# Fillers, an order on VectorE, a residual sum in PSUM and the last stores of a two-layer tower on eight cores

## The chip, the cores and the metric

The kernel runs on the eight cores of one Trainium2 chip. Each core works on its own four images and holds all weights itself; the cores exchange nothing. The time is in device microseconds, and it is that of the slowest core.

## The reference, cut to what matters

For 32 images, 36 patches and one class token each (37 rows of 192 numbers, float32):

```
h = patches @ W_proj + b_proj (class token in front) + positions
h = h + attention0(norm(h))
h = h + mixture0(norm(h))          # 8 experts, two of them weighted, a norm with gamma and beta behind
h = h + attention1(norm(h))        # the part most of the change lies in
h = h + mixture1(norm(h))          # 8 gated experts, two weighted, and a shared one

attention1(x):
  w      = x @ w_qkv, per head
  logits = sum(w*w / norm(w)^2 over the tokens) * temp     # per token
  Pi     = softmax(logits over the tokens)
  dots   = sum(Pi_norm * w*w)
  out    = -(w * Pi) / (1 + dots) @ w_out + b_out
```

`norm` is a layer norm over the 192 numbers of a row.

## The kernel before, in words

Each core has 4 x 37 = 148 rows. They are worked in two pairs of images, p = 0 and p = 1, of 74 rows each; `h[:, p]` is the residual stream of a pair. The program is written out by hand, one straight list of instructions for each engine, and semaphores tie the lists together. So the order on an engine is the order in the code, and an instruction that waits holds up everything behind it on its engine.

`keep_warm(pe, bank, n)` issues n matmuls of zeros (1 x 512, bfloat16; line 405), whose result nobody reads. They are the fillers of the title. The table `WARM` (line 45) says how many stand at each named place.

The places that the change and the prediction speak of, in the order of the program:

- **The start.** TensorE issues the fillers named `patches`, waits for the first half of the patches and projection weights, multiplies 12 records of it (line 906), waits for the second half and multiplies the other 12. A float32 matmul shows as two records.
- **The norms ahead of the second attention.** For a pair: `bn_stats` (line 270), `bn_aggr` (line 274) on VectorE, a power for the reciprocal deviation on GpSimd (line 278), and `normed` on VectorE (line 283), which writes the rows that TensorE turns (line 293). ScalarE copies the turned rows out (line 316), and TensorE multiplies them by `w_qkv` (lines 1016 and 1022). VectorE's `w_sums(p)` and `w_norms(p)` (lines 717 to 726) make the norms of w over the tokens; from them come the selectors for `token_logits(p)` on TensorE (line 1029).
- **The logits and the softmax.** `token_max(p)` (line 734), the exponential on ScalarE (line 530), `token_recip(p)` (line 738), `token_weights(p)` (line 742) and `token_sums(p)` (line 748) give the weights that TensorE spreads over the rows in `weights_spread(p)` (line 1036). VectorE then forms `pi_w2`, `pi_w`, the dots (lines 753 to 773) and `weighted(p)` (line 779), whose halves TensorE takes in `attention_out(p)` (line 1043).
- **The residual and the last norm.** VectorE adds the result in PSUM to `h[:, p]` (line 784), and the norm follows as above. TensorE turns the rows (lines 299 and 301), they are copied out, and the router's matmul (line 1081) follows, with fillers `parts0`, `norm3` and `parts1` between. Then the second mixture begins (line 376).
- **The end.** VectorE adds the mixture to `h` in two column parts (lines 890 and 894). The output leaves in four DMAs: two on SP's queue for pair 0 as soon as that pair's sum is done, two on ScalarE's queue for pair 1 (lines 451 and 558). Each pair of DMAs takes the rows 0 to 63 and 64 to 73.

Of the kernel before, what the change touches and what calls it, by code (L numbers as in the profile page):

```python
# [17 lines left out]
ALU = mybir.AluOpType  # L18
# [4 lines left out]
D = 192  # L23
# [3 lines left out]
RT = 2 * NTOK  # L27
# [10 lines left out]
QJ = 6  # L38
# [6 lines left out]
WARM = {"patches": 8, "norm0": 8, "turn0": 2, "thrice": 4, "turn1": 2, "softmax0": 2, "norm1": 13, "norm2": 9, "turn2": 2, "spread0": 2, "w_norms": 4, "softmax1": 8, "ctx1": 4, "norm3": 4, "parts0": 3, "parts1": 2}  # L45
# [34 lines left out]
def body(nc, a, ctx):  # L80
# [21 lines left out]
    def second(i):  # L102
# [118 lines left out]
    pq_set, pi_done, o_w, o_out, o_done, bo_added, o_added = (sem(n) for n in (  # L221
        "token_weights_set", "token_weights_spread", "w_pi", "ctx1_scaled", "att1_out_done", "bout_added", "att1_added"))
# [6 lines left out]
    R_B, LG_B = 1, (2, 2)  # L229
# [38 lines left out]
    def norm_stats(dve, s, p, src, ready, n):  # L268
        dve.wait_ge(ready, n)
        dve.bn_stats(stats[:, s, p, 0:6], src[:, p, :]).then_inc(st[p], 1)  # L270
# [9 lines left out]
    def normed(dve, k, p):  # L280
        s = SLOT[k]
        dve.wait_ge(rs[p], s + 1)
        dve.tensor_scalar(xn[k][:, p, 0:D], h[:, p], mv[:, s, p, 0:1], rstd[:, s, p:p + 1], ALU.subtract, ALU.mult).then_inc(xns[p], 1)
# [126 lines left out]
    with nc.Block() as block:  # L410
        @block.sync
        def _(sp):
# [74 lines left out]
        def _(act):  # L487
# [51 lines left out]
            parts_turned(act, 0, lambda out, v: act.activation(out, v, ACT.Copy))  # L539

# [15 lines left out]
            act.wait_ge(m_added, NP)  # L556
            for q in ROW_PARTS:
                act.dma_start(a["out"][q, 1], h[q, 1]).then_inc(stored, 16)

        @block.vector  # L560
        def _(dve):
# [16 lines left out]
            for p in range(NP):  # L578
                dve.wait_ge(tok_done, p + 1)
                dve.tensor_tensor(h[:, p], bank(TOK_B[p], RT, D), row["pos"], ALU.add).then_inc(tok_added, 1)  # L580
                if p:
                    dve.wait_ge(eps_set, 2)
                    norm_mean(dve, 0, 0)
                norm_stats(dve, 0, p, h, tok_added, p + 1)
# [57 lines left out]
            norm_stats(dve, 1, 0, h, c_added, 1)  # L642
# [3 lines left out]
            norm_stats(dve, 1, 1, h, c_added, 2)  # L646
# [134 lines left out]
            def attention_added(p):  # L781
                dve.wait_ge(bo_added, p + 1)
                dve.wait_ge(o_done, p + 1)
                dve.tensor_tensor(h[:, p], h[:, p], bank(O_B[p], RT, D), ALU.add).then_inc(o_added, 1)

# [6 lines left out]
            norm_sums(dve, 2, 0, y0, y_acc[0], E0)  # L792
# [4 lines left out]
            norm_stats(dve, 3, 0, h, y_out[0], 1)  # L797
# [8 lines left out]
            norm_sums(dve, 2, 1, y0, y_acc[1], E0)  # L806
            centred(1)
            mixture_added(1)
            norm_sums(dve, 3, 1, h, y_out[1], 1)
            w_sums(0)  # L810
            normed(dve, ATT1, 1)
# [85 lines left out]
        def _(pe):  # L897
# [140 lines left out]

            def attention_out(p):
                for j in range(QJ):  # L1040
                    if j % (QJ // 2) == 0:
                        pe.wait_ge(o_out, 2 * p + j // (QJ // 2) + 1)
                    mm = pe.matmul(bank(O_B[p], RT, D), ctx1[:, p, j], wo[:, j], start=(j == 0), stop=(j == QJ - 1))  # L1043
                mm.then_inc(o_done, 1)
# [23 lines left out]
            pe.wait_ge(wo_in, 16)  # L1068
            attention_out(0)
            pe.wait_ge(w_out, 2)  # L1070
# [5 lines left out]
            for p in range(NP):  # L1076
                turn_parts(pe, p)
                keep_warm(pe, W_B[1], WARM["parts%d" % p])
                pe.wait_ge(parts_out[p], 1)
                for i, q in enumerate((128, 64)):  # L1080
                    mm = pe.matmul(bank(LG_B[1], RT, 10, 10 * p), xp[0:q, i, pair(p)], rw[0:q, i], start=(i == 0), stop=(i == 1))
                if p == 0:
                    keep_warm(pe, W_B[1], WARM["norm3"])
# [113 lines left out]
```

## Time and profile before

| what | value |
| --- | --- |
| time, median of 3 runs | 102.16 us (102.05, 102.16, 102.48) |
| the profiled execution's own time | 103.0 us |
| its span on the slowest core (core 4) | 101.0 us |
| spans of the eight cores | 99.3 to 101.0 us |
| TensorE busy on core 4 | 95.1 us, 94% of the span |
| VectorE, ScalarE, GpSimd busy | 55.1, 23.7, 9.9 us |
| instructions | 1847 |

The span runs from the first to the last instruction of a core; the time has 2.0 us more around it. A busy TensorE includes the fillers: 81 of them, 22.1 us.

### The profile page before, as it was taken

How to read it: one execution, taken by the hardware profiler on the slowest of the kernel's cores; microseconds unless marked ns; L12 is line 12 of the kernel's file. 1: busy time of each engine (PE TensorE's matmuls, PEld its weight loads, DVE VectorE, ACT ScalarE, POOL GpSimd, SP SyncE). 2: the span in 40 equal slices, each digit the busy share in tenths (PEclk: the TensorE clock that was granted, in tenths of full speed). 3: DMA queues.
4: the chain of work that ended last, by engine and by line, in shares of the span. 5: the costliest groups of instructions: out<-in, count | busy, mean ns of one | idle time of the engine just before them, and what ended most of it. 6: DMA issues, size and time to landing. Idle time of an engine off the chain costs nothing.

```text
span 101.0 us, 1847 instructions; the slowest of 8 cores (99.3 to 101.0 us)
## 1 busy us (share of the span) xinstructions
PE 95.1 (94%) x719; PEld 72.6 (72%) x719; DVE 55.1 (55%) x193; ACT 23.7 (23%) x56; POOL 9.9 (10%) x21
## 2 busy tenths in 40 slices
PE   5869999999999999999999999999999999999970
PEld 1157635886738999888883776676459999999940
DVE  5400686277661850669988066886537056879040
ACT  5000016204603666600013151500100160060100
POOL 0000047000053000002422200002200000000000
PEclk9999999999999999999999999999999999999999
DMA  2899999999999999999999710000000072000001
GB/s 51 195 188 292 206 221 245 251 346 259 198 211 346 187 194 248 189 189 220 219 207 257 303 69 0 0 6 0 0 0 3 2 175 101 0 0 0 0 0 45
DMA packets 6714, 14.20 MB, mean 141 GB/s; under 512 B 929, under 2 KB 2984, under 8 KB 6450
## 3 DMA queue, kind: packets, MB, share of 16 engines
q1 hardware_dynamic: 6606, 14.04, 60.3%
q8 instruction: 5, 0.08, 0.4%
q10 hardware_dynamic: 100, 0.06, 0.2%
q14 instruction: 3, 0.02, 0.1%
HBM read 13.97 MB, written 0.12 MB: 140 GB/s over the span
## 4 chain that ended last, share of the span: by engine, by line
PE 87%; DMA 5%; DVE 4%; issue 1%; ACT 0%; SPq 0%
PE banks L405 15%; PE banks L1005 10%; PE banks L328 9%; PE banks L376 9%; PE banks L906 6%; PE banks L383 5%; PE banks L389 5%; DMA w_tok<-in_w_tok 5%; PE banks L1043 4%; PE banks L1036 3%; PE banks L1016 3%; PE banks L396 2%; PE banks L923 2%; PE banks L961 2%; PE banks L943 2%; PE banks L933 2%
## 5 line engine op out<-in xcount | busy, mean ns | idle before, releaser
L405 PE MATMUL banks<-zeros_to_keep_warm 128*1 128x512 bf16 x81 | 22.1, 403 | 1.2 <-DVE zeros_to_keep_warm L562 1.2
L405 PEld LDWEIGHTS banks<-zeros_to_keep_warm 128*1 128x1 bf16 x81 | 5.6, 86 | 9.8 <-issue 2.5
L278 POOL TENSOR_TENSOR rstd<-mean_var,minus_half 74x1 f32<-74x1 f32 x10 | 5.5, 558 | 58.4 <-DVE mean_var L274 58.4
L1005 PE MATMUL banks<-w_ffn_up,hidden 128*74 128x192 f32 x64 | 10.6, 326 | 0.0
L1005 PEld LDWEIGHTS banks<-w_ffn_up,hidden 128*74 128x74 f32 x64 | 9.3, 145 | 1.1
L376 PE MATMUL banks<-turned_parts,w_gate_up_first 128*128 128x148 f32 x72 | 9.8, 293 | 0.0
L376 PEld LDWEIGHTS banks<-turned_parts,w_gate_up_first 128*128 128x128 f32 x72 | 9.2, 190 | 0.2 <-issue 0.2
L328 PE MATMUL banks<-turned,w_ffn_down 96*128 96x148 f32 x64 | 8.5, 290 | 0.0
L328 PEld LDWEIGHTS banks<-turned,w_ffn_down 96*128 96x128 f32 x64 | 8.2, 190 | 0.0
L316 ACT ACTIVATE turned<-banks 96x148 f32<-96x148 f32 (+1 forms) x5 | 1.5, 293 | 25.6 <-PE banks L293 25.6
L906 PE MATMUL banks<-w_tok,shared_by_attentions 128*74 128x192 f32 x24 | 6.2, 440 | 1.1 <-DMA w_tok<-in_w_tok 1.1
L906 PEld LDWEIGHTS banks<-w_tok,shared_by_attentions 128*74 128x74 f32 x24 | 4.8, 206 | 3.1 <-DMA w_tok<-in_w_tok 2.0
L700 DVE SCALAR_TENSOR_TENSOR mixture<-banks,gate_steps,mixture 74x192 f32<-74x192 f32 x14 | 5.8, 412 | 2.1 <-PE banks L1005 1.7
L342 DVE TENSOR_TENSOR hidden<-hidden,gates_spread 128x148 f32<-128x148 f32 (+1 forms) x22 | 5.9, 308 | 1.2 <-DMA gates_spread<-gate_rows 0.9
L846 DVE TENSOR_TENSOR hidden<-hidden,banks 128x444 f32<-128x444 f32 x6 | 3.7, 615 | 4.8 <-ACT hidden L544 4.5
L516 ACT ACTIVATE hidden<-banks,pack 128x148 f32<-128x148 f32 x16 | 5.3, 381 | 3.2 <-PE banks L328 3.2
L544 ACT ACTIVATE hidden<-banks 128x444 f32<-128x444 f32 x6 | 3.2, 541 | 8.2 <-PE banks L383 8.2
L383 PE MATMUL banks<-turned_parts,w_gate_up_last 64*128 64x148 f32 x72 | 5.1, 292 | 0.0
L383 PEld LDWEIGHTS banks<-turned_parts,w_gate_up_last 64*128 64x128 f32 x72 | 4.6, 187 | 0.3 <-issue 0.3
L389 PE MATMUL banks<-hidden,w_ffn_down 128*128 128x148 f32 x36 | 4.8, 292 | 0.0
L389 PEld LDWEIGHTS banks<-hidden,w_ffn_down 128*128 128x128 f32 x36 | 4.6, 190 | 0.2 <-issue 0.2
L1043 PE MATMUL banks<-w_att_out,shared_by_attentions 128*74 128x192 f32 x24 | 4.3, 331 | 0.0
(161 smaller groups left out, 118.2 us busy)
## 6 DMA issues: line engine op xcount, KB each, us to landing
w_gate_up_first<-in_w_gate_up SPq DMA_DIRECT2D x3, 768.0 KB, 16.0
w_gate_up_last<-in_w_gate_up SPq DMA_DIRECT2D x6, 384.0 KB, 19.0
w_ffn_down<-in_w_ffn_down SPq DMA_DIRECT2D x1, 1728.0 KB, 24.9
w_ffn_down<-in_w_ffn_down SPq DMA_DIRECT2D x4, 384.0 KB, 10.1
w_ffn_up<-in_w_ffn_up SPq DMA_DIRECT2D x1, 1536.0 KB, 15.9
gates_spread<-gate_rows SPq DMA_DIRECT2D x1, 666.0 KB, 4.5
w_tok<-in_w_tok SPq DMA_DIRECT2D x2, 288.0 KB, 5.9
w_att_out<-in_w_att_out SPq DMA_DIRECT2D x1, 576.0 KB, 10.3
```

The source lines that it names most:

```text
L278: pool.tensor_tensor(rstd[:, s, p:p + 1], mv[:, s, p, 1:2], mhalf[:], ALU.pow).then_inc(rs[p], 1)
L328: mm = pe.matmul(out, w[:, i], xt[k][:, i, t], start=(i == 0), stop=(i == 1))
L342: dve.tensor_tensor(z[q0:q1, t], z[q0:q1, t], gb[q0:q1, e], ALU.mult).then_inc(zg1, 1)
L376: pe.matmul(hidden1_tile(b, s, k), gu_a[:, BT * b + s, k], xp[:, 0], start=(s == 0), stop=False)
L383: mm = pe.matmul(hidden1_tile(b, s, k), gu_b[half, BT * b + s, k], xp[half, 1], start=False, stop=(s == BT - 1))
L389: mm = pe.matmul(bank(OUT1_B[0], n=NT), dn1[:, t, 0:128], z[:, t], start=(t == 0), stop=(t == T1 - 1))
L405: pe.matmul(bank(b, 1), warm[:, 0:1], warm[:], start=True, stop=True)
L516: act.activation(z[:, t], bank(HID0_B[t // 2 % 3], n=NT, at=NT * (t % 2)), ACT.Gelu, bias=pack[:, K_DB + t:K_DB + t + 1]).then_inc(act0, 1)
L700: dve.scalar_tensor_tensor(y0[:, p], bank(OUT0_B[n % 4], RT, D), pr[:, p, e:e + 1], y0[:, p] if e else xn[FFN0][:, p], ALU.mult, ALU.add). ...
L906: mm = pe.matmul(bank(TOK_B[p], RT, D), x[:, c, pair(p)], wt[:, c], start=(c == 0), stop=(c == KP - 1))
L1005: mm = pe.matmul(bank(OUT0_B[n % 4], RT, D), z[:, 2 * e + i, pair(p)], up0[:, 2 * e + i], start=(i == 0), stop=(i == 1))
L1043: mm = pe.matmul(bank(O_B[p], RT, D), ctx1[:, p, j], wo[:, j], start=(j == 0), stop=(j == QJ - 1))
```

## The change

Five things are changed:

1. `WARM`: `patches` 8 to 11, `norm2` 9 to 5, `w_norms` 4 to 1, `softmax1` 8 to 9, `ctx1` 4 to 2.
2. VectorE does `normed` of pair 1 ahead of `w_sums` of pair 0, and `token_weights` and `token_sums` of pair 1 ahead of all steps of the dots of pair 0.
3. The residual of the second attention is put into PSUM by a matmul of `h[:, p]` with the identity, ahead of `attention_out(p)`, which then accumulates onto it. VectorE's addition is gone; its norm reads PSUM. ScalarE copies the sum from PSUM to `h`, and TensorE waits for both copies before the second mixture, which reuses a bank of them.
4. The router's logits move from bank 2 to bank 3, and the last fillers from bank 3 to bank 5.
5. Two stores in place of four: rows 0 to 63 of both pairs on ScalarE's queue, rows 64 to 73 of both on SP's, each behind both pairs' last additions.

```
-WARM = {"patches": 8, ... "norm2": 9, ... "w_norms": 4, "softmax1": 8, "ctx1": 4, ...}
+WARM = {"patches": 11, ... "norm2": 5, ... "w_norms": 1, "softmax1": 9, "ctx1": 2, ...}
...
-    R_B, LG_B = 1, (2, 2)
+    R_B, LG_B = 1, (2, 3)
...
+    def attention_sum(p):
+        return bank(O_B[p], RT, D)
+
-    def normed(dve, k, p):
+    def normed(dve, k, p, src=None):
...
+    def store(eng, q):
+        eng.wait_ge(m_added, NP)
+        eng.dma_start(a["out"][q], h[q]).then_inc(stored, 16)
...
-            sp.wait_ge(m_added, 1)
-            for q in ROW_PARTS:
-                sp.dma_start(a["out"][q, 0], h[q, 0]).then_inc(stored, 16)
-            sp.wait_ge(stored, NP * len(ROW_PARTS) * 16)
+            store(sp, ROW_PARTS[1])
+            sp.wait_ge(stored, len(ROW_PARTS) * 16)
...
+            for p in range(NP):
+                act.wait_ge(xns[p], FFN1 + 1)
+                act.activation(h[:, p], attention_sum(p), ACT.Copy).then_inc(h_out, 1)
...
-            act.wait_ge(m_added, NP)
-            for q in ROW_PARTS:
-                act.dma_start(a["out"][q, 1], h[q, 1]).then_inc(stored, 16)
+            store(act, ROW_PARTS[0])
...
+            normed(dve, ATT1, 1)
             w_sums(0)
-            normed(dve, ATT1, 1)
             w_norms(0)
...
+            token_weights(1)
+            token_sums(1)
             dots_sums(0)
-            token_weights(1)
             dots_plus(0)
-            token_sums(1)
...
-                attention_added(p)
-                norm_sums(dve, 4, p, h, o_added, p + 1)
-                normed(dve, FFN1, p)
+                norm_sums(dve, 4, p, attention_sum(p), o_done, p + 1)
+                normed(dve, FFN1, p, attention_sum(p))
...
+            def residual_in(p):
+                pe.wait_ge(bo_added, p + 1)
+                pe.wait_ge(l_exp, NP)
+                pe.matmul(bank(O_B[p], RT, D), ident[0:RT, 0:RT], h[:, p], start=True, stop=False)
...
+            residual_in(0)
             attention_out(0)
+            residual_in(1)
...
+            pe.wait_ge(h_out, NP)
             for group in (range(0, 3), range(3, NB)):
```

VectorE around the norms of pair 1, before: the sums over w of pair 0 (`w_norms`) stand ahead of the normalization (`normed`).

```order
L274 BN_AGGR mean_var<-stats 74x2
L717 TENSOR_REDUCE w_norms<-shared_by_attentions 128x12
L719 TENSOR_SCALAR w_norms<-w_norms 128x12
L283 TENSOR_SCALAR normed<-h,mean_var,rstd 74x192
L723 RECIPROCAL w_norms<-w_norms 128x12
```

The same place in the changed kernel:

```order
L274 BN_AGGR mean_var<-stats 74x2
L286 TENSOR_SCALAR normed<-h,mean_var,rstd 74x192
L724 TENSOR_REDUCE w_norms<-shared_by_attentions 128x12
L726 TENSOR_SCALAR w_norms<-w_norms 128x12
L730 RECIPROCAL w_norms<-w_norms 128x12
```

The normalization has moved ahead of two instructions; nothing was added.

VectorE around the token weights of pair 1, before, from the reciprocal of the softmax on: steps of pair 1 (`token_weights`) and of the dots of pair 0 alternate.

```order
L738 RECIPROCAL token_sums<-token_sums 64x1
L761 TENSOR_REDUCE dots<-shared_by_attentions 128x12
L742 SCALAR_TENSOR_TENSOR token_weights,token_sums<-token_exps,token_sums,const 64x74
L765 TENSOR_TENSOR dots<-dots,banks 128x12
L748 SCALAR_TENSOR_TENSOR token_weights<-token_sums,const 64x2
L769 RECIPROCAL dots<-dots 128x12
```

In the changed kernel:

```order
L745 RECIPROCAL token_sums<-token_sums 64x1
L749 SCALAR_TENSOR_TENSOR token_weights,token_sums<-token_exps,token_sums,const 64x74
L755 SCALAR_TENSOR_TENSOR token_weights<-token_sums,const 64x2
L768 TENSOR_REDUCE dots<-shared_by_attentions 128x12
L772 TENSOR_TENSOR dots<-dots,banks 128x12
L776 RECIPROCAL dots<-dots 128x12
```

Both steps of the weights now stand ahead of the reduction of the dots.

TensorE from the spreading of pair 0's weights (`head_spread`) to the end of the attention's output, before:

```order
L1036 MATMUL banks<-token_weights,head_spread 128x76 x6
L405 MATMUL banks<-zeros_to_keep_warm 1x512 x4
L1029 MATMUL banks<-shared_by_attentions,head_selectors 32x37 x12
L405 MATMUL banks<-zeros_to_keep_warm 1x512 x8
L1036 MATMUL banks<-token_weights,head_spread 128x76 x6
L1043 MATMUL banks<-w_att_out,shared_by_attentions 74x192 x6
L405 MATMUL banks<-zeros_to_keep_warm 1x512 x4
L1043 MATMUL banks<-w_att_out,shared_by_attentions 74x192 x6
```

In the changed kernel:

```order
L1037 MATMUL banks<-token_weights,head_spread 128x76 x6
L413 MATMUL banks<-zeros_to_keep_warm 1x512
L1030 MATMUL banks<-shared_by_attentions,head_selectors 32x37 x12
L413 MATMUL banks<-zeros_to_keep_warm 1x512 x9
L1037 MATMUL banks<-token_weights,head_spread 128x76 x6
L1043 MATMUL banks<-h,const 74x192
L1049 MATMUL banks<-w_att_out,shared_by_attentions 74x192 x6
L1043 MATMUL banks<-h,const 74x192
L413 MATMUL banks<-zeros_to_keep_warm 1x512 x2
L1049 MATMUL banks<-w_att_out,shared_by_attentions 74x192 x6
```

Three fillers fewer stand ahead of the logits of pair 1, one more behind them, two fewer ahead of the last output, and a matmul of `h` stands ahead of each output.

## Rows read from the trace of the kernel before

**Rows 1.** The page: shares of the chain that ended last, by engine.

```profile
PE 87%; DMA 5%; DVE 4%; issue 1%; ACT 0%; SPq 0%
```

**Rows 2.** Spans of the cores: us, granted clock.

```profile
core 2: 100.2 us, clock 1.000
...
core 4: 101.0 us, clock 1.000
```

**Rows 3.** TensorE on core 4, in time: start, us, instruction, [idle before <-releaser].

```profile
1.19 3.57 PE L405 MATMUL banks<-zeros_to_keep_warm 128*1 128x512 bf16 x8 [1.19 <-DVE zeros_to_keep_warm L562]
5.81 6.24 PE L906 MATMUL banks<-w_tok,shared_by_attentions 128*74 128x192 f32 x24 [1.05 <-DMA w_tok<-in_w_tok]
```

**Rows 4.** TensorE on core 2, the same stretch.

```profile
5.23 2.17 PE L906 MATMUL banks<-w_tok,shared_by_attentions 128*74 128x192 f32 x12 [0.47 <-DMA w_tok<-in_w_tok]
8.60 2.17 PE L906 MATMUL banks<-w_tok,shared_by_attentions 128*74 128x192 f32 x12 [1.20 <-DMA w_tok<-in_w_tok]
```

**Rows 5.** TensorE on core 1, the same stretch.

```profile
4.69 2.66 PE L906 MATMUL banks<-w_tok,shared_by_attentions 128*74 128x192 f32 x12
8.21 2.17 PE L906 MATMUL banks<-w_tok,shared_by_attentions 128*74 128x192 f32 x12 [0.86 <-DMA w_tok<-in_w_tok]
```

**Rows 6.** All engines on core 4, 53 to 56 us, in time.

```profile
53.22 2.10 PE L405 MATMUL banks<-zeros_to_keep_warm 128*1 128x512 bf16 x9
...
53.67 0.55 POOL L278 TENSOR_TENSOR rstd<-mean_var,minus_half 74x1 f32<-74x1 f32 x1 [1.20 <-DVE mean_var L274]
...
54.64 0.37 DVE L283 TENSOR_SCALAR normed<-h,mean_var,rstd 74x192 f32<-74x192 f32 x1
...
55.25 0.35 PE L293 MATMUL banks<-const,normed 74*128 74x74 f32 x2
```

**Rows 7.** The chain that ended last on core 4, 59 to 76 us: start, us, what.

```profile
59.55 1.56 PE banks L1036 x12
61.11 0.59 PE banks L405 x3
...
62.52 0.19 DVE token_sums L734
...
64.28 1.56 PE banks L1036 x12
65.84 2.10 PE banks L1043 x12
67.94 0.95 PE banks L405 x4
68.89 2.10 PE banks L1043 x12
...
73.75 0.21 PE banks L299
```

**Rows 8.** VectorE on core 4, 60 to 73 us, in time.

```profile
60.70 0.31 DVE L726 TENSOR_TENSOR head_selectors<-selectors_by_temperature,w_norms 128x144 f32<-128x144 f32 x1
...
63.24 0.59 DVE L761 TENSOR_REDUCE dots<-shared_by_attentions 128x12 f32<-128x444 f32 x1
...
64.07 0.15 DVE L748 SCALAR_TENSOR_TENSOR token_weights<-token_sums,const 64x2 f32<-64x2 f32 x1
...
65.87 0.62 DVE L753 TENSOR_TENSOR shared_by_attentions<-shared_by_attentions,banks 128x444 f32<-128x444 f32 x1 [0.50 <-PE banks L1036]
...
68.31 0.69 DVE L779 TENSOR_TENSOR shared_by_attentions<-shared_by_attentions,dots 128x222 f32<-128x222 f32 x2
...
72.73 0.38 DVE L283 TENSOR_SCALAR normed<-h,mean_var,rstd 74x192 f32<-74x192 f32 x1 [0.66 <-POOL rstd L278]
```

**Rows 9.** The end on core 4, in time: last additions, then the issue of the stores.

```profile
97.79 0.35 DVE L894 TENSOR_TENSOR h<-h,banks 74x64 f32<-74x64 f32 x2
98.03 1.10 SPq L451 DMA_DIRECT2D out<-h  x2
98.17 1.47 ACTq L558 DMA_DIRECT2D out<-h  x2
```

More of the change, by code:

```diff
@@ L43 @@
 ATT0, FFN0, ATT1, FFN1 = range(NS)
-WARM = {"patches": 8, "norm0": 8, "turn0": 2, "thrice": 4, "turn1": 2, "softmax0": 2, "norm1": 13, "norm2": 9, "turn2": 2, "spread0": 2, "w_norms": 4, "softmax1": 8, "ctx1": 4, "norm3": 4, "parts0": 3, "parts1": 2}
+WARM = {"patches": 11, "norm0": 8, "turn0": 2, "thrice": 4, "turn1": 2, "softmax0": 2, "norm1": 13, "norm2": 5, "turn2": 2, "spread0": 2, "w_norms": 1, "softmax1": 9, "ctx1": 2, "norm3": 4, "parts0": 3, "parts1": 2}
 C_ID = 0
@@ L220, in body @@
     n_step, l_step, o_step = ([sem("%s_steps%d" % (n, p)) for p in range(NP)] for n in ("w_norm", "token", "dots"))
-    pq_set, pi_done, o_w, o_out, o_done, bo_added, o_added = (sem(n) for n in (
-        "token_weights_set", "token_weights_spread", "w_pi", "ctx1_scaled", "att1_out_done", "bout_added", "att1_added"))
+    pq_set, pi_done, o_w, o_out, o_done, bo_added, h_out = (sem(n) for n in (
+        "token_weights_set", "token_weights_spread", "w_pi", "ctx1_scaled", "att1_out_done", "bout_added", "att1_sum_out"))
     m_first, m_added, stored = sem("mixture1_first_added"), sem("mixture1_added"), sem("stored")
@@ L269, in norm_stats @@
         dve.wait_ge(ready, n)
-        dve.bn_stats(stats[:, s, p, 0:6], src[:, p, :]).then_inc(st[p], 1)
+        dve.bn_stats(stats[:, s, p, 0:6], src).then_inc(st[p], 1)
     def norm_mean(dve, s, p):
@@ L583, in _ @@
                     norm_mean(dve, 0, 0)
-                norm_stats(dve, 0, p, h, tok_added, p + 1)
+                norm_stats(dve, 0, p, h[:, p], tok_added, p + 1)
             norm_mean(dve, 0, 1)
@@ L641, in _ @@
             ctx_recip(1)
-            norm_stats(dve, 1, 0, h, c_added, 1)
+            norm_stats(dve, 1, 0, h[:, 0], c_added, 1)
             ctx_normed(1)
@@ L645, in _ @@
             ctx_added(1)
-            norm_stats(dve, 1, 1, h, c_added, 2)
+            norm_stats(dve, 1, 1, h[:, 1], c_added, 2)
             norm_mean(dve, 1, 1)
@@ L791, in _ @@
                 accumulate(0, e)
-            norm_sums(dve, 2, 0, y0, y_acc[0], E0)
+            norm_sums(dve, 2, 0, y0[:, 0], y_acc[0], E0)
             centred(0)
@@ L796, in _ @@
             mixture_added(0)
-            norm_stats(dve, 3, 0, h, y_out[0], 1)
+            norm_stats(dve, 3, 0, h[:, 0], y_out[0], 1)
             accumulate(1, 2)
@@ L804, in _ @@
                 accumulate(1, e)
-            norm_sums(dve, 2, 1, y0, y_acc[1], E0)
+            norm_sums(dve, 2, 1, y0[:, 1], y_acc[1], E0)
             centred(1)
             mixture_added(1)
-            norm_sums(dve, 3, 1, h, y_out[1], 1)
+            norm_sums(dve, 3, 1, h[:, 1], y_out[1], 1)
+            normed(dve, ATT1, 1)
             w_sums(0)
-            normed(dve, ATT1, 1)
             w_norms(0)
@@ L1042, in attention_out @@
                         pe.wait_ge(o_out, 2 * p + j // (QJ // 2) + 1)
-                    mm = pe.matmul(bank(O_B[p], RT, D), ctx1[:, p, j], wo[:, j], start=(j == 0), stop=(j == QJ - 1))
+                    mm = pe.matmul(bank(O_B[p], RT, D), ctx1[:, p, j], wo[:, j], start=False, stop=(j == QJ - 1))
                 mm.then_inc(o_done, 1)
@@ L1077, in _ @@
                 turn_parts(pe, p)
-                keep_warm(pe, W_B[1], WARM["parts%d" % p])
+                keep_warm(pe, TURN_B[ATT1][1], WARM["parts%d" % p])
                 pe.wait_ge(parts_out[p], 1)
```

8 lines of the change are left out of this document (2 added, 6 removed).

## The prediction

> **What bounds the kernel now.** I read the spans of the cores first, then the chain that ended last, then the stretches of the timeline that the change touches.
>
> The chain is TensorE's for 87% of the span [rows 1]. What matters is therefore when TensorE may go on, and how much of its own work lies on that chain. A filler on the chain is free only as long as TensorE would have waited anyway.
>
> The spans show that core 4 sets the time, and that it is an exception: 101.0 us against 100.2 us on core 2, the next [rows 2]. The reason is at the start. On core 4 the eight fillers end at 4.76 us, TensorE waits 1.05 us for the first weights, and then the 24 records of the patches take 6.24 us [rows 3]. On core 2 the gap is 0.47 us, and each 12 records take 2.17 us [rows 4]. So core 4 worked at the low one of TensorE's two levels (1.2 and 2.4 GHz) until late in that stretch. The page's column of the granted clock reads 1.0 here, so it is the length of the records that tells. Core 2 then waits 1.20 us for the second half and still runs its records in 2.17 us [rows 4]: a gap behind the rise did not bring the low level back.
>
> **The change, part by part.**
>
> *Fillers at the start.* Three more. At the rate of the eight (3.57 / 8 = 0.45 us) they end at 1.19 + 11 x 0.45 = 6.1 us at the latest; core 4's weights come at 5.81 us [rows 3]. The gap is closed, and the rise should have come by then. Core 4 then does as core 2 does, whose second half ends at 10.77 us [rows 4], against 12.05 us [rows 3]. In the profiled execution the slowest span falls from 101.0 to 100.2 us: **-0.8 us**. A core whose weights come early is delayed by up to 3 x 0.45 = 1.3 us, but must wait for the second half anyway. The least such wait is core 1's, 0.86 us, behind a first half of 2.66 us [rows 5], of which 2.66 - 2.17 = 0.49 us is low rate that the fillers would now absorb: 1.3 - 0.49 is under 0.86. So no cost there.
>
> In the timed runs this term is probably missing. The profiled execution took 103.0 us, 2.0 us more than its span. Core 2's span plus 2.0 us is 102.2 us, which is the median of the runs, 102.16 us. I read this as runs in which no core started low, and count **0** against the median.
>
> *Normalization ahead of `w_sums`.* Before, GpSimd's power ends at 54.22 us, but VectorE starts the normalization at 54.64 us, because the sums stand ahead of it; TensorE turns the rows at 55.25 us [rows 6]. It can now start at about 54.25 us, 0.39 us earlier, which is **-0.39 us** for the turning, if the fillers don't hold it. Nine fillers took 2.10 us [rows 6]; five take 1.17 us and end at 54.39 us, ahead of the turning at 54.86 us. TensorE then idles about half a microsecond; see the rivals. The sums come later by one normalization, 0.37 us, and the selectors made from them are needed by TensorE only behind six matmuls of w.
>
> *Fillers `w_norms`, 4 to 1.* They stand between the spreading of pair 0, which starts at 59.55 us and gives way at 61.11 us [rows 7], and the logits of pair 1. These need the selectors, ready at 60.70 + 0.31 = 61.01 us [rows 8], so four fillers hold them up. One filler takes 0.23 us [rows 6]; three fewer give 3 x 0.23 = **-0.69 us**. The selectors are no new limit: shifted by 0.39 us they come at 60.62 us, TensorE at 60.95 us. The maximum of the logits moves from 62.52 us [rows 7] to 61.44 us.
>
> *Token weights ahead of the dots.* Before, the reduction of the dots (63.24 us, 0.59 us) stands ahead of them, and the last step of the weights ends at 64.22 us [rows 8], which starts the spreading at 64.28 us [rows 7]. Shifted by 0.39 + 0.69 = 1.08 us it would end at 63.14 us, and without the reduction ahead of it about half a microsecond sooner still, near 62.6 us, when the spreading could start. But nine fillers from about 61.23 us on take 9 x 0.23 = 2.1 us, to 63.35 us. So the fillers now end this wait: the spreading starts at 63.35 instead of 64.28 us, **-0.93 us in all so far**, not -1.5 us. The reduction of the dots starts near 62.7 us, about 0.5 us earlier than before. VectorE idled 0.50 us ahead of `pi_w2` of pair 1 [rows 8]; with TensorE 0.93 us and VectorE 0.5 us earlier, 0.07 us of that is left, so VectorE isn't the bound yet.
>
> *Residual through PSUM and `ctx1`, 4 to 2.* Twelve records of the output matmul take 2.10 us [rows 7], 0.175 us each; a matmul of `h` with 192 columns is two records, 0.35 us, and there are two on the path: **+0.70 us**. Two fillers fewer: 2 x 0.23 = **-0.46 us**. From the spreading on, TensorE needs 1.56 + 0.35 + 2.10 + 0.35 + 0.46 us and starts the last output at 63.35 + 4.82 = 68.17 us, against 68.89 us [rows 7]: **-0.72 us**. VectorE's `weighted` moves from 68.31 us [rows 8] to 67.4 us, so TensorE, not VectorE, sets this start.
>
> VectorE's two additions go, but they are off the path: for pair 1 the normalized rows are there at 72.73 + 0.38 = 73.11 us [rows 8], and TensorE turns them at 73.75 us [rows 7], held by the fillers between. That slack of 0.64 us also hides what a norm that reads PSUM may cost more. ScalarE's two copies hide behind the same fillers and the router; without that cover each would cost about as much as a normalization, 0.38 us [rows 8]. From 75.2 us on TensorE is busy to the end and moves as a whole.
>
> *Stores.* Before, the last addition ends at 97.79 + 0.35 = 98.14 us, ScalarE's queue issues two stores in 1.47 us, to 99.64 us, and the span ends at 101.0 us [rows 2, 9]. One store fewer can give up to 1.47 / 2 = 0.74 us. It gives nothing if the bytes, which are the same, set the end; and SP's store, issued at 98.03 us before [rows 9], now waits for the second addition, up to +0.14 us. Between +0.14 and -0.74 us I take **-0.35 us**: a whole issue goes from the queue that is last, but the store that stays carries twice the bytes.
>
> The Trainium skill, "DMA: Bandwidth & Descriptors", section "Issuing engines are not separate DMA queues", says that what the issue takes is usually small beside the DMA itself. By that rule this term would be near 0; here the issue takes 1.47 us of the last 2.9 us, so I don't follow it whole, and keep it as a rival.
>
> *Sum.* Profiled: 103.0 - 0.8 - 0.72 - 0.35 = 101.1 us. Against the median: 102.16 - 0.72 - 0.35 = **101.1 us**.
>
> **Rivals.**
>
> *The low level comes back (slower).* The half microsecond of idleness ahead of the turning of pair 1, with only five fillers before it, takes the clock down in the chain of small steps. Price: the patches show it; 24 records took 6.24 us at mostly the low rate and 2 x 2.17 us at the high one, 1.9 us for one such stretch [rows 3, 4]. 101.1 + 1.9 = 103.0 us. It decides from a loss of about 1.6 us on, most of such a stretch. Against it: core 2 idled 1.20 us and kept the rate [rows 4].
>
> The Trainium skill, "TensorE: Matmul & The Clock Gate", section "A second HAM failure mode: psum-queue depth-cycling", tells of short idle times between groups of matmuls that make the clock swing; what core 2 shows disagrees for one gap.
>
> *The bytes set the end.* The stores give nothing: 102.16 - 0.72 = 101.4 us. For it: 101.0 - 99.64 = 1.36 us pass from the last issue to the end of the span [rows 2, 9]. Against it: the last store can't start before it is issued.
>
> *Only the norms' shift arrives*, because the added filler and two matmuls of the residual eat the rest (a longer matmul than I count, or a VectorE that starts later): 102.16 - 0.39 - 0.35 = 101.4 us. With both together, 101.8 us, no measurable change.
>
> *The low start is in the timed runs too.* The run of 102.48 us speaks for it, that of 102.05 us against it. With half of 0.8 us more: 100.7 us.
>
> **How the numbers follow.** Forecast as worked out 58%, bytes set the end 14%, only the norms' shift 9%, low start counts 12%, low level comes back 7%. Half a per cent, 0.51 us, is about what a measurement of this kernel can tell from no change; so "faster" is below 101.65 us. All cases but the last are faster, save the overlap of the two small ones and of their errors (8%): faster 0.86, same 0.08, slower 0.06. The range goes from 100.3 us (low start counts, and the issue term at its bound, 0.39 us more) to 101.8 us (both small cases together).
>
> **What would show it.** The profile after should show on every core no gap above a few tenths ahead of the patches and no core with records at the low rate; the normalization of pair 1 within 0.1 us of GpSimd's power; the spreading of pair 1 ended by fillers, not by VectorE; the last output starting about 0.7 us earlier relative to the start of the second attention; and one issue on ScalarE's queue of about 0.7 us with a shorter tail behind it. I am wrong if fillers between 54 and 70 us take 0.45 us each, if the tail from the last addition stays at 2.9 us, or if VectorE's `pi_w2` of pair 1 no longer waits for TensorE.

## The result and the profile after

| what | before | changed |
| --- | --- | --- |
| median, runs of one chip | 102.32 us (102.05 to 102.77, 4 runs) | 101.08 us (101.05, 101.08, 101.25) |
| ratio to before | | 0.9857 (0.982 to 0.9894) |
| profiled execution, slowest span | 103.0 us, 101.0 us | 101.05 us, 99.3 us |

A fourth run of the changed kernel, 116.34 us (with it the median is 101.16 us), is left out here, as are all such runs below, because the cores of one die had a lower granted clock in it. The forecast was 101.1 us. The sum came out; its terms did not all come out, and that is what the rest is about.

The span of the slowest core, changed kernel (the fastest has 97.8 us), to be read beside [rows 2]:

```profile
core 1: 99.3 us, clock 1.000
```

TensorE at the start on core 1, in time (start, us, instruction, [idle before <- releaser]), beside [rows 3 to 5]:

```profile
1.19 4.13 PE L413 MATMUL banks<-zeros_to_keep_warm 128*1 128x512 bf16 x11 [1.19 <-DVE zeros_to_keep_warm L569]
5.25 2.17 PE L907 MATMUL banks<-w_tok,shared_by_attentions 128*74 128x192 f32 x12
8.91 2.17 PE L907 MATMUL banks<-w_tok,shared_by_attentions 128*74 128x192 f32 x12 [1.49 <-DMA w_tok<-in_w_tok]
```

No core had a gap ahead of the first records, and none ran them at the low rate for long: 2.17 to 2.25 us for the first 12 where a wait divides them, 4.89 us at most for 24 (core 0, 0.55 us more than twice 2.17 us), against 6.24 us on core 4 of before.

All engines of core 1 around the turning of pair 1, beside [rows 6]:

```profile
52.44 1.24 PE L413 MATMUL banks<-zeros_to_keep_warm 128*1 128x512 bf16 x5
...
52.89 0.55 POOL L278 TENSOR_TENSOR rstd<-mean_var,minus_half 74x1 f32<-74x1 f32 x1 [1.20 <-DVE mean_var L274]
...
53.47 0.38 DVE L286 TENSOR_SCALAR normed<-h,mean_var,rstd 74x192 f32<-74x192 f32 x1 [0.66 <-POOL rstd L278]
...
53.90 0.35 PE L296 MATMUL banks<-const,normed 74*128 74x74 f32 x2 [0.23 <-DVE normed L286]
```

GpSimd's power ends at 52.89 + 0.55 = 53.44 us, and the normalization starts 0.03 us behind it. TensorE turns the rows 53.90 - 53.44 = 0.46 us behind the power; before it was 55.25 - 54.22 = 1.03 us [rows 6]. From here the two kernels can be laid side by side, each counted from the end of this power. The chain that ended last, core 1 (start, us, what), beside [rows 1, 7]:

```profile
PE 72%; DVE 10%; DMA 7%; issue 3%; POOL 2%; SPq 1%; ACT 0%; DVEq 0%; POOLq 0%
```

```profile
58.20 1.56 PE banks L1037 x12
...
60.47 1.94 PE banks L413 x9
62.41 1.49 PE banks L1037 x12
...
67.18 2.10 PE banks L1049 x12
...
70.82 0.95 PE banks L413 x4
71.78 0.21 PE banks L302
```

The chain counts a step that follows another on the same engine from the modelled end of that other. Before, the spreading of pair 1 waited for VectorE and has the same start in both views, 64.28 us; in the changed kernel it follows the fillers, so the table takes its start from TensorE's timeline:

```profile
62.34 1.56 PE L1037 MATMUL banks<-token_weights,head_spread 64*128 64x76 f32 x12
```

| us behind GpSimd's power | before [rows 6, 7] | changed | moved in all | predicted |
| --- | --- | --- | --- | --- |
| turning of pair 1 | 1.03 | 0.46 | -0.57 | -0.39 |
| spreading of pair 0 | 5.33 | 4.76 | -0.57 | -0.39 |
| spreading of pair 1 | 10.06 | 8.90 | -1.16 | -0.93 |
| last output | 14.67 | 13.74 | -0.93 | -0.72 |
| last turning | 19.53 | 18.34 | -1.19 | -0.72 |

In the timelines each of these steps is the same on all eight cores within 0.03 us, before and after.

VectorE on core 1 in the same stretch, beside [rows 8]:

```profile
61.67 0.15 DVE L755 SCALAR_TENSOR_TENSOR token_weights<-token_sums,const 64x2 f32<-64x2 f32 x1
...
66.38 0.69 DVE L786 TENSOR_TENSOR shared_by_attentions<-shared_by_attentions,dots 128x222 f32<-128x222 f32 x2
...
70.57 0.47 DVE L286 TENSOR_SCALAR normed<-banks,mean_var,rstd 74x192 f32<-74x192 f32 x1 [0.66 <-POOL rstd L278]
```

The weights of pair 1 are ready at 61.82 us and the spreading starts at 62.34 us, behind nine fillers: fillers end this wait now, as forecast. The normalization of pair 1 is done at 71.04 us and turned at 71.78 us, again behind fillers. Of the prediction's signs of being wrong, two don't appear: nine fillers take 2.10 us, 0.23 us each, and VectorE still idles 0.13 us ahead of `pi_w2` of pair 1 (63.81 to 63.94 us). The third, the tail, differs from core to core.

The end, on core 0 and on core 1: last additions, then the issue of the stores, beside [rows 9]; the row of core 1's queue q8 counts instruction fetches in the span (packets, MB, share).

```profile
95.75 0.35 DVE L895 TENSOR_TENSOR h<-h,banks 74x64 f32<-74x64 f32 x2
...
96.13 0.54 ACTq L407 DMA_DIRECT2D out<-h  x1
```

```profile
95.82 0.35 DVE L895 TENSOR_TENSOR h<-h,banks 74x64 f32<-74x64 f32 x2
...
96.20 0.54 ACTq L407 DMA_DIRECT2D out<-h  x1
...
q8 instruction: 6, 0.10, 0.4%
```

From the last addition to the end core 0 takes 98.7 - 96.10 = 2.6 us, core 4 of before took 101.0 - 98.14 = 2.86 us [rows 2, 9]. Core 1 takes 99.3 - 96.17 = 3.1 us; it has a sixth instruction fetch in its span, where core 0 has five. The kernel before has the sixth fetch too, on cores 0, 2, 5 and 6 of its profile, with tails of 2.95 to 3.33 us; its core 4 has five.

### The profile page after: what moved, and what is told of

Read it like the earlier page. It is cut to its first block, busy times and chain, and to the rows that moved or that the text cites. A ratio compares the mean times of both kernels' runs of the same rounds, so it can differ in the third digit from the quotient of the medians.

```text
span 99.3 us, 1843 instructions; the slowest of 8 cores (97.8 to 99.3 us)
## 1 busy us (share of the span) xinstructions
PE 92.5 (93%) x718; PEld 71.3 (72%) x718; DVE 55.2 (56%) x191; ACT 24.2 (24%) x58; POOL 9.8 (10%) x21
## 4 chain that ended last, share of the span: by engine, by line
PE 72%; DVE 10%; DMA 7%; issue 3%; POOL 2%; SPq 1%; ACT 0%; DVEq 0%; POOLq 0%
PE banks L379 10%; PE banks L413 9%; PE banks L331 9%; PE banks L1006 7%; DMA w_tok<-in_w_tok 7%; PE banks L386 5%; PE banks L392 5%; PE banks L1049 4%; PE banks L1037 3%; DVE mixture L707 3%; PE banks L399 2%; PE banks L924 2%; POOL rstd L278 2%; PE banks L907 2%; PE banks L962 2%
## 5 line engine op out<-in xcount | busy, mean ns | idle before, releaser
L413 PE MATMUL banks<-zeros_to_keep_warm 128*1 128x512 bf16 x76 | 20.9, 403 | 1.2 <-DVE zeros_to_keep_warm L569 1.2
L907 PE MATMUL banks<-w_tok,shared_by_attentions 128*74 128x192 f32 x24 | 4.3, 331 | 1.5 <-DMA w_tok<-in_w_tok 1.5
L907 PEld LDWEIGHTS banks<-w_tok,shared_by_attentions 128*74 128x74 f32 x24 | 3.3, 145 | 2.6 <-DMA w_tok<-in_w_tok 1.8
```

The lines of the kernel that those rows point to most:

```text
L907: mm = pe.matmul(bank(TOK_B[p], RT, D), x[:, c, pair(p)], wt[:, c], start=(c == 0), stop=(c == KP - 1))
```

## The experiments

Four kernels ran on one chip beside the kernel before (102.8 us there), then three and four more, then one; all ratios are to the kernel before on the same chip. Where only one execution was timed, no ratio is given.

### The changed kernel again

No edit.

> The changed kernel once more, as the measure for the three beside it. First theory (the prediction's sum, corrected by the trace after): the stretch from the first w matmul of pair 0 to the first matmul of the second mixture takes 23.0 us against 24.2 us before, the tail 2.6 us on cores without a late instruction fetch and about 3.0 us on cores with one, no core runs the patches at the low rate; the ratio to the kernel before is 0.985 to 0.988. Rival (the gain of the first measurement was partly a chance of the runs of before): ratio 0.990 to 0.993.

Measured: 101.36 us (101.09, 101.23, 101.48, 102.28), ratio 0.989 (0.9839 to 0.994). That lies between the two theories, and its interval holds both, so the ratio decides nothing; the trace does. The steps from the norms on are those of the table above; no core had a sixth instruction fetch, and the tail behind the last addition was 2.6 us on all eight.

### Eight fillers at the start

```diff
-WARM = {"patches": 11, ...
+WARM = {"patches": 8, ...
```

> The changed kernel with eight fillers at the start in place of eleven. First theory (the three fillers count nothing in the median): a median within 0.2 us of the changed kernel's. Rival (a core that starts at the low rate is common in timed runs): the median 0.4 to 0.8 us above, with single cores whose span lies 0.8 to 1.3 us above the others.

Measured: 101.33 us, ratio 0.9867 (0.9833 to 0.9901), no different from the eleven. The profile is not so plain. Core 6, with the longest gap:

```profile
5.61 5.94 PE L907 MATMUL banks<-w_tok,shared_by_attentions 128*74 128x192 f32 x24 [0.85 <-DMA w_tok<-in_w_tok]
```

Core 6 worked much of its patches at the low rate and ended them at 11.55 us; with eleven fillers the latest core of the two profiled executions ended at 11.08 and 11.25 us. So the three fillers do close the gap and end the low start, and the latest core's patches end 0.3 to 0.5 us earlier than here, but in the timed runs that is not to be seen. Nor is core 6 alone: cores 0, 1 and 3 also lose 0.6 to 1.2 us, most of it to the low rate, in this profile.

The other profiles say more than this one. Five kernels have eight fillers at the start: the kernel before, this one, and the three below under "What held the turning of pair 1". In each of the five profiles one to four cores (nine of 40) take at least 1.5 us longer for their 24 records than twice 2.17 us, and the latest core ends its patches at 11.55 to 12.06 us. In the nine profiles with eleven fillers no core takes more than 0.55 us longer, and the latest ends at 10.81 to 11.70 us. The low start is thus common with eight fillers. The median of this one comparison shows no price for it; why not, no run here settles.

### Four stores

```diff
-            store(sp, ROW_PARTS[1])
+            sp.wait_ge(m_added, 1)
+            for q in ROW_PARTS:
+                sp.dma_start(a["out"][q, 0], h[q, 0]).then_inc(stored, 16)
...
-            store(act, ROW_PARTS[0])
+            act.wait_ge(m_added, NP)
+            for q in ROW_PARTS:
+                act.dma_start(a["out"][q, 1], h[q, 1]).then_inc(stored, 16)
```

> The changed kernel with the four stores of before. First theory (the issue and the landing of the stores matter): the time from the last addition to the end of the span is 2.85 us on cores without an instruction fetch in the tail, against 2.6 us with two stores, and the median lies 0.1 to 0.35 us above the changed kernel's. Rival (the bytes set the end): the same tail and the same median within 0.1 us.

Measured: 101.76 us, ratio 0.9901 (0.9863 to 0.9938). The time can't tell it from the two stores, but the trace can, and its tail is the one that the first theory expected. Core 0:

```profile
95.13 0.35 DVE L899 TENSOR_TENSOR h<-h,banks 74x64 f32<-74x64 f32 x2
...
95.52 1.48 ACTq L569 DMA_DIRECT2D out<-h  x2
```

Its span is 98.4 us, so the tail is 98.4 - 95.48 = 2.9 us, 0.3 us more than with two stores. The issue is 1.48 - 0.54 = 0.94 us longer, but behind it only 98.4 - 97.00 = 1.4 us pass, in place of 98.7 - 96.67 = 2.0 us: the one large store gives back 0.6 us. That its twice 48 KB are the reason is not shown: the large one of two has 96 KB, the last of four on that queue 7.5 KB, and no kernel varies the size alone. On core 0 of the changed kernel the DMA engines move nothing in the last 0.7 us of the span (from 98.0 us on), so the bytes alone don't set the end. On two cores (1 and 5, six instruction fetches each) the tail was 3.1 and 3.2 us.

### Without the residual in PSUM

```diff
+            def attention_added(p):
+                dve.wait_ge(bo_added, p + 1)
+                dve.wait_ge(o_done, p + 1)
+                dve.tensor_tensor(h[:, p], h[:, p], bank(O_B[p], RT, D), ALU.add).then_inc(o_added, 1)
...
-                norm_sums(dve, 4, p, attention_sum(p), o_done, p + 1)
-                normed(dve, FFN1, p, attention_sum(p))
+                attention_added(p)
+                norm_sums(dve, 4, p, h[:, p], o_added, p + 1)
+                normed(dve, FFN1, p)
...
-            residual_in(0)
...
-            residual_in(1)
```

ScalarE's copies and TensorE's wait for them go as well.

> The changed kernel with VectorE's addition of the residual in place of the two matmuls with the identity; all else, the fillers too, as in the changed kernel. First theory (what the two matmuls cost on TensorE is given back by the earlier normalization of pair 0): the last output matmul starts 0.2 us earlier after the spreading of pair 1, but the turning of pair 0 follows it 0.2 us later; the stretch to the second mixture within 0.1 us of the changed kernel's, and so the median. Rival A (the matmuls only cost, as the prediction's sum had it): 0.2 to 0.4 us faster than the changed kernel. Rival B (the sum in PSUM is what gained): 0.3 us or more slower.

Measured: 100.65 us, ratio 0.9814 (0.9775 to 0.9854). TensorE and VectorE on core 1:

```profile
62.17 1.56 PE L1041 MATMUL banks<-token_weights,head_spread 64*128 64x76 f32 x12
...
66.65 2.17 PE L1053 MATMUL banks<-w_att_out,shared_by_attentions 128*74 128x192 f32 x12 [0.30 <-DVE shared_by_attentions L784]
...
68.43 0.38 DVE L287 TENSOR_SCALAR normed<-h,mean_var,rstd 74x192 f32<-74x192 f32 x1 [0.66 <-POOL rstd L279]
...
68.95 0.26 PE L303 MATMUL banks<-const,normed 74*128 74x74 f32 x1
...
71.57 0.28 PE L303 MATMUL banks<-const,normed 74*128 74x74 f32 x1
```

From the spreading (62.17 us) to the last output (66.65 us) it is 4.48 us, where the changed kernel's timeline has 62.34 to 67.11 us, 4.77 us. The two matmuls of `h` cost 0.29 us, not 0.70, because without them TensorE waits 0.30 us for VectorE there. From the last output to the turning of pair 0 it is 2.30 us against 67.11 to 69.12 us, 2.01 us: here the addition costs the 0.29 us back. To the last turning it is 9.40 us against 71.71 - 62.34 = 9.37 us. In the trace the residual through PSUM is neutral. Its time is the best of the four by 0.5 to 0.9% in the ratios, and its interval overlaps those of the two kernels above and not that of the four stores. No step of the profile answers to it, so whether it is faster is left open; the mean span of a core is 98.4 us against 98.6 us, and most of the difference lies in the slowest core of each run (98.9 against 99.6 us in the mean).

### What held the turning of pair 1: three kernels

Each is the kernel before with one or both edits.

```diff
-WARM = {... "norm2": 9, ...
+WARM = {... "norm2": 5, ...
```

```diff
+            normed(dve, ATT1, 1)
             w_sums(0)
-            normed(dve, ATT1, 1)
```

Only five fillers in place of nine:

> The kernel before with one edit: five fillers in place of nine ahead of the turning of pair 1 (norm2). Read: the time from the end of GpSimd's power to the start of TensorE's turning of pair 1, 1.03 us in the kernel before (54.22 to 55.25 us on core 4) and 0.46 us in the changed one (53.44 to 53.90 us on core 1). First theory (VectorE's order alone held the turning, as the prediction sums it): no change, 1.0 us. Rival (both held it, the fillers a little longer than VectorE: the normalized rows were there at 54.64 + 0.37 = 55.01 us, 0.24 us ahead of the turning): about 0.15 us less, 0.85 to 0.9 us, and VectorE's normalization named as releaser.

Only VectorE's order:

> The kernel before with one edit: VectorE normalizes pair 1 ahead of the sums over w of pair 0; the nine fillers stay. Read: from the end of GpSimd's power to the turning of pair 1, 1.03 us before. First theory (VectorE's order alone held it): 0.39 us less, about 0.65 us. Rival (nine fillers end the wait at 55.25 us whatever VectorE does): no change, 1.0 us, with TensorE going from filler to turning without a gap.

Both:

> The kernel before with both edits: the normalization of pair 1 first, and five fillers in place of nine. Both theories: the turning comes as soon as the normalization is done, about 0.46 us behind GpSimd's power, as in the changed kernel, 0.57 us less than before. If it were less than 0.45 us less, another part of the change would have given the rest.

One profile and one time each (102.57, 102.55 and 102.19 us, the kernel before 102.41 us, too close to tell apart); core 1 of the three in this order:

```profile
52.23 0.54 POOL L278 TENSOR_TENSOR rstd<-mean_var,minus_half 74x1 f32<-74x1 f32 x1 [1.20 <-DVE mean_var L274]
...
53.20 0.37 DVE L283 TENSOR_SCALAR normed<-h,mean_var,rstd 74x192 f32<-74x192 f32 x1
...
53.63 0.35 PE L293 MATMUL banks<-const,normed 74*128 74x74 f32 x2 [0.61 <-DVE normed L283]
```

```profile
52.56 0.54 POOL L278 TENSOR_TENSOR rstd<-mean_var,minus_half 74x1 f32<-74x1 f32 x1 [1.20 <-DVE mean_var L274]
...
53.14 0.38 DVE L283 TENSOR_SCALAR normed<-h,mean_var,rstd 74x192 f32<-74x192 f32 x1 [0.66 <-POOL rstd L278]
...
54.15 0.35 PE L293 MATMUL banks<-const,normed 74*128 74x74 f32 x2
```

```profile
52.36 0.55 POOL L278 TENSOR_TENSOR rstd<-mean_var,minus_half 74x1 f32<-74x1 f32 x1 [1.20 <-DVE mean_var L274]
...
53.37 0.35 PE L293 MATMUL banks<-const,normed 74*128 74x74 f32 x2 [0.23 <-DVE normed L283]
```

From the power's end to the turning: 0.86, 1.05 and 0.46 us, where before had 1.03 us; all eight cores of each profile agree within 0.03 us. The first theory fails; the rival expected 0.85 to 0.9 us and 1.0 us for the first two, and holds within 0.05 us. The order alone gives nothing: the rows are ready at 53.52 us and TensorE, still in fillers, takes them at 54.15 us. Fewer fillers alone give 0.17 us. Both together give 0.57 us. Two waits ended 0.17 us apart, and only who removes both gets past the first.

### Fewer fillers at the last norm, and at the spreading

```diff
-WARM = {... "norm3": 4, ...
+WARM = {... "norm3": 2, ...
```

> The changed kernel with two fillers in place of four at norm3, ahead of the last turning of pair 1. Read, on core 1 of the changed kernel: the normalization of pair 1 ends at 70.57 + 0.47 = 71.04 us, the turning starts at 71.71 us behind fillers. First theory (the four fillers end this wait): the turning comes 2 x 0.23 = 0.47 us earlier, relative to the start of the last output matmul (71.71 - 67.11 = 4.60 us, then about 4.15 us). Rival (the copies or the norm hold it): no change, 4.6 us.

```diff
-WARM = {... "softmax1": 9, ...
+WARM = {... "softmax1": 6, ...
```

> The changed kernel with six fillers in place of nine at softmax1, ahead of the spreading of pair 1. Read: from the start of the spreading of pair 0 to that of pair 1 (58.20 to 62.34 us, 4.14 us on core 1 of the changed kernel) and from there to the last output matmul (67.11 us, 4.77 us). Both theories: the spreading starts as soon as the weights are there (61.67 + 0.15 us), some 0.45 us earlier. First theory (TensorE sets the start of the last output, as the prediction has it): the second stretch stays 4.77 us, and the last output is 0.45 us earlier. Rival (VectorE has become the bound behind the spreading: its steps from 59.35 to 67.07 us stand back to back but for 0.13 us at 63.81 us): the second stretch grows to about 5.1 us, and only 0.1 to 0.15 us arrive.

Measured, one profile and one time each: 100.56 and 100.65 us. TensorE on core 1 of the first, then TensorE and VectorE on core 1 of the second:

```profile
66.53 2.17 PE L1049 MATMUL banks<-w_att_out,shared_by_attentions 128*74 128x192 f32 x12
...
70.70 0.28 PE L302 MATMUL banks<-const,normed 74*128 74x74 f32 x1
```

```profile
61.59 1.56 PE L1037 MATMUL banks<-token_weights,head_spread 64*128 64x76 f32 x12
...
65.86 0.69 DVE L786 TENSOR_TENSOR shared_by_attentions<-shared_by_attentions,dots 128x222 f32<-128x222 f32 x2
...
66.36 2.17 PE L1049 MATMUL banks<-w_att_out,shared_by_attentions 128*74 128x192 f32 x12
```

In the first the last turning comes 70.70 - 66.53 = 4.17 us behind the last output, 0.43 us sooner: the fillers ended that wait. In the second the spreadings start at 57.90 and 61.59 us, 3.69 us apart in place of 4.14 us, and the last output still follows 4.77 us behind. The rival is wrong, and its arithmetic shows why: it counted both halves of `weighted` (0.69 us), but TensorE starts with the first. On the changed kernel that half ends near 66.38 + 0.35 = 66.73 us, 0.38 us ahead of TensorE; with six fillers VectorE is still 0.15 us ahead (65.86 + 0.35 = 66.21 us, output at 66.36 us). TensorE's own work sets this step, with little to spare.

### No late fillers at all

```diff
-WARM = {... "norm2": 5, "turn2": 2, "spread0": 2, "w_norms": 1, "softmax1": 9, "ctx1": 2, "norm3": 4, "parts0": 3, "parts1": 2}
+WARM = {... "norm2": 0, "turn2": 0, "spread0": 0, "w_norms": 0, "softmax1": 0, "ctx1": 0, "norm3": 0, "parts0": 0, "parts1": 0}
```

> The changed kernel without any filler from the norm of pair 1 ahead of the second attention to the second mixture (norm2, turn2, spread0, w_norms, softmax1, ctx1, norm3, parts0 and parts1 all 0). It tells of the rival that the low clock level comes back. First theory (idle times of this size leave the rate as it is): the records of the last output take 2.1 to 2.2 us for 12 as now, the second mixture takes its 23.0 us, and the kernel is up to 1 us faster than the changed one, about 100.3 us. Rival (the idle times bring the low level back): records take up to twice as long somewhere between the logits and the first third of the second mixture, and the time rises by about 1.9 us over the changed kernel, to about 103 us or more.

Measured: 106.48 us, ratio 1.0378 (1.0332 to 1.0424). The rival holds. TensorE on core 1, in time, and its stretches there (us, busy time of each engine, then the granted clock, DMA share and GB/s):

```profile
53.55 0.35 PE L296 MATMUL banks<-const,normed 74*128 74x74 f32 x2 [1.39 <-DVE normed L286]
54.28 2.74 PE L1017 MATMUL banks<-turned,w_qkv 128*128 128x74 f32 x12 [0.38 <-ACT turned L319]
```

```profile
52.00:54.00 2.00, 0.50 (x6) 0.21 (x4) 1.31 (x4) 1.04 (x3) 0.54 (x1) 1.00 1.00 245
54.00:56.00 2.00, 1.72 (x9) 1.72 (x9) 0.72 (x4) 0.23 (x1) 0.58 (x1) 0.60 0.91 367
56.00:58.00 2.00, 2.00 (x31) 1.79 (x31) 0.06 (x1) 0.00 (x0) 0.00 (x0) 0.50 0.31 126
```

TensorE worked 0.50 of the 2 us from 52 us on; then the granted clock fell to 0.50, the low level (1.2 of 2.4 GHz), and stayed there until about 71.5 us. All eight cores fell. Without the fillers the chain has less in it, and it still takes longer: the price is far above the 1.9 us that the prediction took from the patches, since the low level lasted some 17 us here.

### Only the first of those gaps

```diff
-WARM = {... "norm2": 5, ...
+WARM = {... "norm2": 0, ...
```

> The changed kernel with one edit: no filler ahead of the turning of pair 1 in the norms before the second attention (norm2 5 to 0); all other fillers stay. In the kernel without any late filler the granted clock fell to half behind this place, where TensorE had idled 1.39 us from 52.15 us on and 0.38 us once more; in the changed kernel TensorE idles there 0.23 us. First theory (this one gap takes the clock down): the w_qkv records of pair 1 take about 2.7 us for 12 in place of 1.56 us, the low level lasts for some part of the second attention, and the time rises by 1 to 5 us over the changed kernel. Rival (it takes several gaps, as core 2 of the kernel before idled 1.20 us between its patches and kept the rate): no change in any record, and about the time of the changed kernel, 101.1 us.

Measured: 115.06 us, which is not compared: all six executions have two to four cores at a granted clock of about 0.8, and on those of the profiled one, cores 2 and 3, it fell between 11 and 12 us, far ahead of the edit. The six other cores of the profile tell enough. Core 0 and core 1:

```profile
53.04 0.35 PE L296 MATMUL banks<-const,normed 74*128 74x74 f32 x2 [1.39 <-DVE normed L286]
...
54.26 2.84 PE L1017 MATMUL banks<-turned,w_qkv 128*128 128x74 f32 x12
```

```profile
53.16 0.35 PE L296 MATMUL banks<-const,normed 74*128 74x74 f32 x2 [1.39 <-DVE normed L286]
...
53.96 1.56 PE L1017 MATMUL banks<-turned,w_qkv 128*128 128x74 f32 x12
```

The same gap of 1.39 us took the clock down on core 0 and not on core 1. Cores 0, 5 and 7 fell and have spans of 102.8 to 104.1 us; cores 1, 4 and 6 didn't, with 97.7 to 98.0 us. In all six executions 32 cores are left when those at about 0.8 are set aside: 26 have a mean granted clock of 0.93 to 0.95, like cores 0, 5 and 7 here, and 6 have 0.99 to 1.00. So neither theory holds whole: one gap is enough, and on the same program it decides from core to core. The time being that of the slowest of eight cores, such a gap costs 5 to 6 us as soon as one core falls.

The Trainium skill, "TensorE: Matmul & The Clock Gate", section "A second HAM failure mode: psum-queue depth-cycling", tells of short idle times between groups of matmuls that make the clock swing. By these two kernels the trace agrees in part: 1.39 us of idleness, granted 0.50 behind it; but it is one fall and one rise some 10 to 17 us later, and no swing. Not every shorter idle time does it: with five fillers on the kernel before, TensorE idled 0.61 us ahead of this turning on all eight cores, and none fell.

### Fewer fillers at three places

```diff
-WARM = {... "softmax1": 9, "ctx1": 2, "norm3": 4, "parts0": 3, ...
+WARM = {... "softmax1": 6, "ctx1": 2, "norm3": 2, "parts0": 2, ...
```

> The changed kernel with fewer fillers at three places: softmax1 9 to 6, norm3 4 to 2, parts0 3 to 2. Expected to be faster than the changed kernel. First theory (fillers end all three waits): 0.45 us at the spreading, 0.23 us at the router and 0.47 us at the last turning, less what the normalization of pair 1 then holds: about 1.1 us earlier at the second mixture, 100.1 us. Rival (VectorE is the bound behind the spreading): 0.1 to 0.15 us there, and 0.6 us ahead of the last turning: about 0.7 us, 100.5 us. If the fillers were needed for the clock, it would be slower than the changed kernel.

Measured: 99.86 us, ratio 0.9742 (0.9705 to 0.9779), faster than both kernels. TensorE on core 1:

```profile
57.69 1.56 PE L1037 MATMUL banks<-token_weights,head_spread 64*128 64x76 f32 x12
...
70.12 0.28 PE L302 MATMUL banks<-const,normed 74*128 74x74 f32 x1
```

From the spreading of pair 0 to the last turning it is 12.43 us, where the changed kernel has 71.71 - 58.20 = 13.51 us by its timeline: 1.08 us, as the first theory had it. No core fell to the low level.

## Why the prediction came out, step by step

*Start fillers, 0 against the median.* The one timed comparison bears the 0 out (0.9867 with eight, 0.989 with eleven, same chip), but the reason given for it fails. The prediction read runs near the median as runs in which no core started low; in each of the five profiles with eight fillers one to four cores did, also in executions of 100.9 to 102.6 us. The rival "the low start is in the timed runs too" was right about the cores, and the time doesn't show its price. That the 0 came out has no shown cause.

*Normalization ahead of `w_sums`, -0.39 us.* Mis-sized: -0.57 us. The prediction moved the turning by what VectorE gains and kept the 0.24 us between the rows and the turning, which were the fillers' [rows 6]: the rows were ready at 55.01 us, the turning came at 55.25 us. The three kernels show that the order alone is worth 0 and the cut from nine to five is what lets it count.

*`w_norms` and the token weights, another -0.54 us to the spreading of pair 1.* Measured -0.59 us, with fillers as what ends the wait. The third of the three kernels above has both edits at the norms and neither of these, and keeps the two spreadings 4.72 us apart (4.73 us before); so these two and the filler added at `softmax1` make the difference, and no kernel takes them apart.

*Residual and `ctx1`, +0.21 us from there to the last output.* Measured +0.23 us. That a term of +0.70 us was "on the path" hid a coincidence: undone, it gives only 0.29 us, as VectorE is next.

*"VectorE's two additions go, but they are off the path".* This step failed. It was checked for pair 1 alone. For pair 0 the kernel before has, on core 4:

```profile
68.82 2.17 PE L1043 MATMUL banks<-w_att_out,shared_by_attentions 128*74 128x192 f32 x12
...
70.54 0.38 DVE L283 TENSOR_SCALAR normed<-h,mean_var,rstd 74x192 f32<-74x192 f32 x1 [0.66 <-POOL rstd L278]
...
71.06 0.25 PE L299 MATMUL banks<-const,normed 74*128 74x74 f32 x1
```

The rows are ready at 70.92 us and turned at 71.06 us, 2.24 us behind the start of the output, whose modelled end is 68.82 + 2.17 = 70.99 us. In the changed kernel, with the rows ready at 68.70 us, well ahead, the turning follows 2.01 us behind the start of the output (67.11 to 69.12 us). So before it was the rows, with the addition ahead of them, that ended this wait, by 0.23 us, and the kernel that brings the addition back has 2.30 us. In the table it is most of the 0.26 us between the last two rows.

*Norms from PSUM.* Hidden, as forecast; the cost is seen, 0.47 us for the normalization against 0.38 us from SBUF. The Trainium skill, "VectorE: DVE Perf Modes", section "Why PSUM operands drop a tier", says that a float32 operand in PSUM takes VectorE's faster mode away; the rows agree in kind.

*Stores, -0.35 us.* Measured -0.26 us on cores without a sixth instruction fetch (one issue of 0.54 us, where about 0.7 us was expected), -0.3 us by the kernel with four stores, and about nothing between cores that have the fetch (2.95 to 3.33 us before, 2.91 to 3.14 us after). Between its bounds, nearer to "the bytes set the end" than taken.

*The low level comes back, 7%.* It didn't: TensorE idled 0.23 us ahead of the turning, not half a microsecond. But the evidence against it was weak. That core 2 of before idled 1.20 us in its patches and kept the rate showed one case of a thing that, at 1.39 us, goes either way; and its price was 5 to 6 us, not 1.9 us.

*The sum.* Chain -1.19 us and stores -0.26 us make -1.45 us between cores without the sixth fetch, about -1.2 us between cores with it, and -0.92 us from core 4 of before (without) to core 1 of the changed kernel (with), where -1.07 us was forecast; the two ratios give -1.46 us (-1.84 to -1.08) and -1.13 us (-1.66 to -0.62), the medians of the first measurement 1.24 us. Two terms that were too small, one too large, a start term of 0 for a reason that fails, and a fetch that comes on some cores of either kernel: that 101.1 us came out so closely is in part luck.

## What to carry to other kernels

Where an engine goes on, look for every wait that ends within a few tenths of the last one, fillers among them: removing one alone may give nothing, removing two gave 0.57 us. Fillers pay for the clock and are charged as soon as they outlast the wait they cover: cut them until the profile names the real releaser, and stop before a gap larger than was seen to be safe at the same place (here 0.61 us left the clock as it was on eight cores in one execution, and 1.39 us did not on most cores). An addition folded into a matmul only moves work between engines; here it cost one what it saved the other.

## What was unexpected of the hardware

- A single idle time of 1.39 us on TensorE took the granted clock to 0.50 on three of six undisturbed cores, in one execution of one program; by the mean granted clocks it was 26 of 32 over six executions. Between the halves of the patches TensorE idled up to 1.99 us (core 5 of the kernel with eight start fillers) and kept the rate.
- With two stores, cores whose span has a sixth instruction fetch on q8 had tails of 2.6 to 3.5 us, all but one over 2.8 us, and the others 2.5 to 2.6 us. Which cores have it changes from run to run (four of eight in the profile of the kernel before and in the first of the changed kernel, none in the second); that the fetch makes the tail longer is a reading of these profiles, and no kernel here tried it.
- A store of 96 KB took 0.54 us to issue and 2.0 us from there to the end of the span; two stores of 48 and 7.5 KB on one queue took 1.48 and 1.4 us.
